# Strip 0's count windows spread over the first four fifths of the head's pieces

### What does this kernel compute?

```python
def sage_conv(x, edge_index, Wl, bl, Wr):
    src, dst = (edge_index[0], edge_index[1])
    msg = x[src]
    agg = jax.ops.segment_sum(msg, dst, num_segments=N_NODES)
    cnt = jax.ops.segment_sum(jnp.ones((edge_index.shape[1],), x.dtype), dst, num_segments=N_NODES)
    agg = agg / jnp.maximum(cnt, 1.0)[:, None]
    return agg @ Wl.T + bl + x @ Wr.T
h = sage_conv(x, edge_index, W1l, b1l, W1r)   # 256 -> 512
h = jax.nn.relu(h)
out = sage_conv(h, edge_index, W2l, b2l, W2r) # 512 -> 256
x = _layernorm(x + out, axis=-1)
```

### Which lines change?

In `first_plan` the 23 windows behind the first two are spread over 4/5 of the 24 pieces of `rest` instead of over all: one window after each piece becomes five windows for four pieces, the last one after piece 19. Pieces 20 to 23, the last four weight turns, have no windows between them. VectorE makes batch 9 right behind the flag, ahead of the branch; in `finish_first` batches 10, 11 and 12 stand ahead of the low parts 0, 1 and 2, and the slots of strip 1 ahead of low part 3 instead of low part 4.

```diff
--- before.py
+++ after.py
@@ -375,7 +375,7 @@
             for i, piece in enumerate(rest):
                 plan.append(piece)
                 plan += after.get(i, [])
-                until = 2 + (WPS - 2) * i // (len(rest) - 1)
+                until = min(WPS, 2 + (WPS - 2) * 5 * i // (4 * (len(rest) - 1)))
                 plan += [("W", k) for k in range(made, until)]
                 made = until
             return plan + [("W", k) for k in range(made, WPS)]
@@ -921,12 +921,14 @@
             dve.wait_ge(odd_summed, 1)
             V.tensor_copy(flag, bank[DEG][0:1, AT_ODD:AT_ODD + 1]).then_inc(flag_ready, 1)
 
+            hot_batch(0, 9)
+
             def finish_first():
                 join_rows(1)
                 for c in range(NSPLIT):
-                    if 9 + c < batches_in(0):
-                        hot_batch(0, 9 + c)
-                    if c == 4:
+                    if c < 3:
+                        hot_batch(0, 10 + c)
+                    elif c == 3:
                         take_slots(1)
                     dve.wait_ge(high_ready, c + 1)
                     low_part(x_in[0:T, c * XC:(c + 1) * XC, :], c * XC, XC, 0)
```

### Where does the old version spend its time?

The page is one execution under the profiler, slowest core; times in us unless marked ns, Lnnn a source line. Parts: engine busy times, 40 slices in busy tenths (PEclk is TensorE's granted clock), DMA queues, the critical chain, the costliest instruction groups (busy, mean ns, idle before and its releaser), DMA issues.

```text
span 529.4 us, 6738 instructions
## 1 busy us (share of the span) xinstructions
PE 503.7 (95%) x2619; PEld 286.0 (54%) x2619; DVE 256.6 (48%) x567; ACT 166.7 (31%) x312; POOL 47.1 (9%) x40
## 2 busy tenths in 40 slices
PE   3888789999999999999999999999999999999995
PEld 3554455445544544554445444545966666666665
DVE  4775666647754865576465344301142264233232
ACT  2357743432243334334423332211233032111111
POOL 5601103001200400030001000100000000000000
PEclk9989999999999999999999999999999999999999
DMA  6581181018231200210030003000549623211111
GB/s 161 109 196 27 34 341 69 0 31 297 58 152 45 71 0 21 75 31 1 23 94 1 0 19 81 19 10 25 142 128 334 238 75 90 59 50 43 55 39 40
DMA packets 23711, 43.45 MB, mean 82 GB/s; under 512 B 3280, under 2 KB 20810, under 8 KB 22907
## 3 DMA queue, kind: packets, MB, share of 16 engines
q1 hardware_dynamic: 21713, 41.53, 26.5%
q0 software_dynamic: 896, 0.90, 0.8%
q10 hardware_dynamic: 1066, 0.53, 0.3%
HBM read 24.85 MB, written 18.10 MB: 81 GB/s over the span
## 4 chain that ended last, share of the span: by engine, by line
PE 86%; DMA 6%; DVE 3%; ACT 3%; issue 1%; SPq 1%; POOL 0%; ACTq 0%; DVEq 0%
PE bank L1199 85%; DMA counts<-in_L_gnn_W1l 3%; DMA work<-z_rows 1%; ACT parts L1077 1%; DMA counts<-in_dst,counts 1%; ACT counts L1084 1%; DVE work L779 1%; DMA counts<-in_dst 1%; SPq L464 1%; DVE counts L801 1%; DVE parts L786 1%; DMA work<-in_src,chunk_index 0%; ACT counts L1062 0%; PE bank L1363 0%; ACT counts L1070 0%
## 5 line engine op out<-in xcount | busy, mean ns | idle before, releaser
L1199 PE MATMUL bank<-counts 128*128 128x500 f32 (+3 forms) x450 | 188.7, 551 | 4.1 <-ACT counts L1070 2.9
L1199 PE MATMUL bank<-counts,parts 125*128 125x500 f16 (+1 forms) x700 | 144.9, 351 | 1.3 <-ACT counts L1084 1.3
L779 DVE TENSOR_TENSOR work<-work 128x1024 f16<-128x1024 f16 (+4 forms) x164 | 108.5, 708 | 68.9 <-PE bank L1199 68.9
L1199 PE MATMUL bank<-parts,counts 125*125 125x512 f16 (+1 forms) x650 | 135.6, 371 | 0.9 <-DVE parts L786 0.9
L1084 ACT CAST counts<-bank 128x500 f16<-128x500 f32 (+1 forms) x157 | 89.5, 576 | 126.6 <-PE bank L1199 126.5
L1199 PEld LDWEIGHTS bank<-parts,counts 125*125 125x125 f16 x650 | 87.3, 136 | 49.2 <-DVE parts L786 1.8
L1199 PEld LDWEIGHTS bank<-counts 128*128 128x128 f32 (+1 forms) x450 | 75.7, 188 | 58.0 <-issue 48.6
L1199 PEld LDWEIGHTS bank<-counts,parts 125*128 125x128 f16 x700 | 61.5, 97 | 56.2 <-issue 2.9
L1199 PEld LDWEIGHTS bank<-work 128*128 128x128 f16 x625 | 48.3, 100 | 57.6 <-issue 39.1
L1199 PE MATMUL bank<-work 128*128 128x125 f16 x625 | 61.4, 222 | 3.5 <-ACT counts L1084 2.1
L1011 DVE SCALAR_TENSOR_TENSOR work<-bank,udegree,work 125x256 f32<-125x256 f32 x25 | 12.1, 483 | 77.0 <-PE bank L1199 55.0
(11 more groups left out here) (110 smaller groups left out, 210.9 us busy)
## 6 DMA issues: line engine op xcount, KB each, us to landing
counts_strips<-counts SPq DMA_DIRECT2D x2, 3125.0 KB, 12.8
counts<-counts_strips SPq DMA_DIRECT2D x1, 6250.0 KB, 22.1
z_rows<-counts SPq DMA_DIRECT2D x25, 120.0 KB
work<-z_rows SPq DMA_DIRECT2D x5, 600.0 KB
work<-residual_rows SPq DMA_DIRECT2D x25, 120.0 KB
out_dram<-work SPq DMA_DIRECT2D x25, 120.0 KB
xs<-in_x SPq DMA_DIRECT2D x6, 480.0 KB
residual_rows<-xs SPq DMA_DIRECT2D x5, 480.0 KB
```

The lines of the kernel that those rows point to most:

```text
L779: return V.tensor_tensor(hot[:, at % 2, 0:pairs, :, 0:r], each, mine, ALU.is_equal)
L1199: return M.matmul(o, a, b, start=start, stop=stop)
```

### How long did it take before?

| | |
|---|---|
| median of 3 runs | 531.45 us (530.66 to 534.27) |
| the profiled execution's own time | 531.27 us |
| its span | 529.4 us |
| TensorE matmul busy | 503.7 us, 95% of the span |
| VectorE busy | 256.6 us, 48% |
| ScalarE busy | 166.7 us, 31% |
| chain that ended last | PE 86%, DMA 6%, DVE 3%, ACT 3% |

### What was predicted before the run?

TensorE was taken to bound the kernel, so a later step 0 moves the end: step 0 near 71.0 instead of 69.03 us, plus 1.4 lost at strip 1's first window, +3.4 in all; 534.9 us, range 532.0 to 537.8.

### Did it help?

New time over old: 1.0108, so slower.

| | before | changed |
|---|---|---|
| median | 531.45 us | 537.85 us (534.25 to 541.17, 11 runs) |
| ratio, 95% interval | | 1.0108 [1.0075, 1.0141] |
| the profiled execution's own time | 531.27 us | 537.39 us |
| its span | 529.4 us | 535.5 us |
| TensorE matmul busy | 503.7 us | 508.3 us |

The account below looks back on a forecast made before the run.

Parts of the forecast that it names:

- The waits on batches 6, 8 and 9: Head: TensorE's product behind batch 6 starts 1.2 us later, batch 8's window waits about 1.8, batch 9's costs about 0.8 more.
- The reason given for these waits: Head: three of VectorE's batches asked for earlier hang on answers that TensorE itself gives; no size of its own.
- The clock: Behind new waits: a 2 us wait was once followed by clock 0.50, so a new one may cost a few tenths more.
- The start of step 0: End of the head: step 0 starts near 71.0 us instead of 69.03.
- 2 us as spared by turns without windows: Last four weight turns: having no windows between them spares about 2 us of ScalarE-paced time.
- VectorE's tail: After the last turn: VectorE owes slots, two low parts and a batch, about 6 us; strip 1's first window loses 1.4 us.
- The rival, 529.5 us: Head: waits on VectorE hide under ScalarE's old ones and only the shorter tail counts; faster by over 1% had chance 0.03.
- the forecast's own sum: Early products: some 4 us behind, one of it windows done sooner; ScalarE makes up a little as 0.9 us waits shrink.

Follow-up runs that it names:

- only the early windows packed: Changed kernel with windows packed up to piece 13, then thinned so the last follows piece 23, slots back ahead of low part 4; 537.63 us, 1.0101 of before.
- windows packed only late: Changed kernel with windows at one per piece up to piece 13, then packed to end after piece 19, tail kept; 534.1 us, 1.0033 of before.

### Why was the prediction right in direction and too small in size?

The main cause of the loss is that windows moved forward in TensorE's program come to VectorE's batches before these are ready: in the changed kernel TensorE waits 1.02 us for batch 5, 0.82 for batch 6, 1.71 for batch 8 and 0.66 for batch 9, 4.2 us together, none of which was there before. Slower products behind the waits add to it. With the early windows back at one per piece and all else of the change in place, the kernel took 534.1 us, 1.0033 of the time before, against 1.0108 [1.0075, 1.0141]; with only the early windows packed it took 537.63 us, 1.0101 [1.0061, 1.0142].

- **Forecast: slower, 534.9 us, a sum of +3.4 us. Measured: 537.85 us, +5.7 by the ratio.** The direction holds, and so do the waits on batches; the time lies at the far edge of the range (532.0 to 537.8, passed by 0.05 us). The ratio is just past 1%, where a chance of 0.15 stood, but its interval reaches below that bound.
- **The waits on batches 6, 8 and 9 (1.2, 1.8, 0.8 us).** Right in size: the product behind batch 6 starts 1.4 us later than before, and the waits on batches 8 and 9 are 1.71 and 0.66. The wait for batch 5, 1.02 us, was left out. The change puts that batch's first window right behind the maximum's transpose; TensorE is through with the transpose at 39.0 us, before at 39.4, and the batch is ready at 40.0, so the full clock of 36 to 39 us (0.50 before) explains at most 0.4 of it.
- **The reason given for these waits, batches that hang on answers of TensorE.** This holds for batches 8 and 9: VectorE stands idle for 2.87 and 2.35 us until TensorE's product comes, and makes the batch behind it, as its program orders. Batches 5 and 6 hang on no such answer: VectorE works without a gap from 34.59 us, where the last piece of x has landed, to the end of batch 6 at 41.89. Batch 8 itself reads nothing of the answer it stands behind; that it could be made during the idle 2.87 us follows from the program, but no run tried it.
- **The clock ("a few tenths more", outside the sum).** This is the term that was mis-sized. In the changed kernel the granted clock is 0.68 (56 to 58 us) and 0.50 (58 to 60), the latter the lower of TensorE's two levels (1.2 GHz of 2.4), behind waits of 1.71, 0.66 and 0.95 us, and 0.50 from 71 to 77, behind one of 2.28. Four f32 products took 3.58 us there instead of 1.94 (+1.6), and step 0's first 16 took 5.36 instead of 3.55 (+1.8). In a second execution of the same kernel the places were others, but the sum much the same: two groups of four f32 products took 3.59 and 3.35 us (+1.7 and +1.4), and step 0's first 16 took 3.54. With the waits behind 50 us filled by 86 small products that nothing reads, the clock stayed at 1.00 from 50 to 80 us and the kernel took 1.0067 [1.0037, 1.0096] of the time before in spite of the added work. Against the changed kernel's two measurements, 1.0108 and 1.0089, that is 2.2 and 1.2 us back, and the intervals overlap, so the size is rough. The waits for batches 5 and 6 were not filled, and the four products behind them still took 3.38 us. The Trainium skill, "Perfetto Trace Analysis", section "Matmul Optimizations", says that the matmul engine scales its power with utilization, so products should run back to back; these two traces agree over 50 to 80 us, with 0.83 where TensorE waited and 1.00 where the waits were filled.
- **The start of step 0 (71.0 us).** It was 73.47. The prediction let ScalarE reach its last high part early enough for the turns to lose little, and counted 2 us as spared by turns without windows. ScalarE reaches its branch on the flag late, because the copy ahead of it waits for a product that the batch waits and the low clock had made over 5 us late (60.70 instead of 55.35): its fourth high part starts at 65.25 us instead of 59.76 (+5.5), and it then works without a gap to the first turns' copies at 70.10, for which the second last turn waits 2.28 us. From strip 3's last early product to step 0 TensorE took 8.8 us (64.63 to 73.47), before 8.2 (60.88 to 69.03), so in this trace nothing was spared. In the second execution of the same kernel that stretch took 6.8 us (71.00 to 77.77): there 1.4 of the 2 us were spared, but step 0 still started later, 35.88 us behind the maximum's transpose against 34.74 in the first execution and 30.07 before.
- **VectorE's tail (+1.4 us at strip 1's first window).** The 6 us behind the last turn are there (slots at 73.11, two low parts, batch ready at about 78.8: 5.7 us), but the lower clock covers them in the changed kernel's trace: the window comes at 79.56. In the second execution, where step 0 ran at full rate, they showed as a wait of 0.87 us; with the waits filled as one of 0.84 us, and with strip 1's slots put back ahead of low part 4 as well that wait was gone (1.0049 [1.0019, 1.0079]). The clock and this tail are two covers of one loss and don't add.
- **One wait went the other way in one execution.** Before, TensorE stood still for 1.44 us at its branch on the flag; in the first trace of the changed kernel none is seen (the next window follows at 62.42 without a gap), in the second it is 1.39 us. The prediction did not have this. That slow products right ahead of the branch hide the wait fits both traces, but is not shown.
- **The rival, 529.5 us,** had the batch waits hide under TensorE's waits for ScalarE. One of the two such waits in the early products did shrink away (0.92 us before), as the forecast's own sum had it; the other, in front of strip 3's first product, is still there (0.95, before 0.94), and the 4.2 us of batch waits are far more than the one that went.

What stays open: how the 5.7 us part exactly. With the windows packed only late the kernel loses 1.8 us, and only early 5.4, with intervals of 1.5 to 2.2 us to either side. Slow products came with both: step 0's first 16 took 5.22 us with the late packing, and four f32 products behind the wait for batch 6 took 3.45 us with the early one.

### What carries over to other kernels?

Before pulling work forward in one engine's order, list for each piece which other engine's product it needs, when that is ready, and what it waits for in turn. Here two batches came behind VectorE's own unbroken work and two behind answers of TensorE; for the latter, moving TensorE's side alone only moved the wait. Where TensorE bounds the kernel, count each new wait twice as a risk: for itself, and for the half clock that a cluster of waits of 0.7 to 2.3 us brought here to the products behind it. Terms at one meeting point (a slow clock on one side, a late engine on the other) are to be compared, not added.

### What did the hardware show beyond that?

The head itself starts in more than one way. In the second profiled execution of the changed kernel (span 539.0 us) the maximum's transpose came at 41.89 us instead of 38.73. Its products of 12 to 23 us took nearly twice as long as the same ones in the kernel before, at a granted clock that is listed as 1.00:

```profile
12.80 3.70 PE L1201 MATMUL bank<-counts 128*128 128x500 f32 x4 [0.67 <-ACT counts L1072]
16.30 3.76 PE L1201 MATMUL bank<-ones,counts 128*100 128x1 f16 x42
```

```profile
12.00:20.00 8.00, 7.33 (x48) 5.08 (x47) 3.28 (x6) 1.15 (x2) 2.01 (x2) 1.00 0.09 22
```

Four f32 products took 3.70 us and 42 narrow ones 3.76; in the profiled execution of before the former took 1.94, and the latter 2.08. So in this stretch the products' own durations tell the rate, and the listed clock does not. It accounts for some 3 us between executions of one kernel, which is why the traces are compared from the maximum on. Three of the seven profiled executions of the changed kernel and its variants start so late (41.5 to 41.9 us, the others 38.2 to 39.5). The kernel before was profiled once, with the early start, and none of its 53 timed executions took more than 535.79 us; whether it starts late as often, and so whether this has a part in the ratios, stays open.

A wait alone doesn't decide the clock: behind one of 1.72 us for the weights' DMA it stayed at 1.00 in the changed kernel (36 to 39 us), behind one of 2.02 us it fell to 0.50 in the kernel before, and behind 1.77 us ahead of the last turns it fell to 0.59 (70 to 74 us) with the windows packed only late, but stayed at 1.00 (70 to 80 us) in the second execution of the changed kernel. The Trainium skill, "TensorE: Matmul & The Clock Gate", section "What's actually happening", tells of two levels, 1.2 and 2.4 GHz, set by how busy the engine has been of late; the rows at 1.00 and 0.50 agree, and we read those between as stretches with a change inside.
